# A language-model block on one core: an earlier transposition of the first maxima, and expert rows loaded in halves

## The diff under test

Attention: the first unit's maxima are transposed behind pair 35 in place of pair 42. Three more pairs follow at once, and the last four pairs stand in the score loop, one each ahead of the fourth, seventh, tenth and twelfth group of keys. Router: the steps of the slot computation on VectorE count on one semaphore in place of nine. Its sync engine loads the identity matrix, waits for the scatters, and loads the first pair's rows before the barrier; the other three ring places are loaded behind it. A load of rows is split in two transfers, the normalized half first, with a semaphore each. Experts: of the next pair's five transposed blocks the last stands behind the first of the five down products.

```diff
+    TURN_LEAD = MAX_UNIT + 3
+    CATCH_UP = (3, 6, 9, 11)
...
-            for n in range(-LEAD, 0):
+            for n in range(-LEAD, TURN_LEAD - LEAD):
                 maximum(0, n, 1)
                 maximum(0, n, 0)
             pe.wait_ge(ident_ok, 1)
...
             turn(0, BANKS - 1)
+            for n in range(TURN_LEAD - LEAD, -len(CATCH_UP)):
+                maximum(0, n, 1)
+                maximum(0, n, 0)
             pe.wait_ge(ones_in, 2 * 2 * 16)
...
                 at = PLACES[1 if last else 0]
+                behind = len(CATCH_UP) if first else 0
                 for n in range(0, TILES, QUAD):
                     lu, k = n // PER_UNIT, n // QUAD % KT
+                    if first and n // QUAD in CATCH_UP:
+                        maximum(step, n // 2 - behind, 1)
+                        maximum(step, n // 2 - behind, 0)
+                        behind -= 1
...
                         i = n + 2 * half
+                        m = i // 2 - behind
...
-                                maximum(step, i // 2, 1)
+                                maximum(step, m, 1)
...
+    def load_rows(self, sp, dram, s, k):
+        n = 2 * CAP
+        src = dram["slot_rows"][bass.ds((s * EXPERT_RING + k) * n, n)].rearrange("(p b) r -> p b r", b=n // P)
+        sp.dma_start(self.rows[:, k, :, 0:DM], src[:, :, 0:DM]).then_inc(self.normed_in[k], 16)
+        sp.dma_start(self.rows[:, k, :, DM:ROW], src[:, :, DM:ROW]).then_inc(self.base_in[k], 16)
...
             loops(chunk)
+            sp.dma_start(experts.ident[:], dram["ident"]).then_inc(experts.ident_in, 16)
+            for k in range(CPB):
+                sp.wait_ge(scattered[k], BATCH * CT * 16)
+            experts.load_rows(sp, dram, 0, 0)
             for k in range(CPB):
                 sp.wait_ge(rows_out[k], BATCH * 16)
-                sp.wait_ge(scattered[k], BATCH * CT * 16)
...
-                dve.wait_ge(top_ok, after(b, k))
-                dve.tensor_tensor(is_top[:, k % 2], ps_l[:], wide(top[:, k % 2]), ALU.is_equal).then_inc(is_top_ok, 1)
+                dve.wait_ge(steps_ok, before(b, k, OVER) + TOP)
+                dve.tensor_tensor(is_top[:, k % 2], ps_l[:], wide(top[:, k % 2]), ALU.is_equal).then_inc(steps_ok, 1)
...
-                sp.dma_start(ident[:], dram["ident"]).then_inc(const_in, 16)
-                for k in range(RING):
-                    load_rows(0, k)
...
-                    load_rows(s + 1, k)
-
+                    experts.load_rows(sp, dram, s + 1, k)
+
+                for k in range(1, RING):
+                    experts.load_rows(sp, dram, 0, k)
...
-                def transpose(s, k):
-                    pe.wait_ge(rows_in[k], s * 16 + 16)
-                    for i in range(NB):
+                def transpose(s, k, blocks=range(NB)):
+                    pe.wait_ge(normed_in[k], s * 16 + 16)
+                    for i in blocks:
...
-                    if not (last and k == RING - 1):
-                        transpose(*nxt(s, k))
+                    more = not (last and k == RING - 1)
+                    if more:
+                        transpose(*nxt(s, k), range(NB - 1))
                     pe.wait_ge(down_in[k], s * 32 + 32)
                     for i in range(NB):
                         down(s, k, i)
+                        if i == 0 and more:
+                            transpose(*nxt(s, k), range(NB - 1, NB))
...
-                    dve.wait_ge(rows_in[k], s * 16 + 16)
+                    dve.wait_ge(base_in[k], s * 16 + 16)
```

More of the change, by code:

```diff
@@ L949, in step_of @@
                             if more:
-                                maximum(step, i // 2, 1)
+                                maximum(step, m, 1)
                         if more:
-                            maximum(step, i // 2, 0)
+                            maximum(step, m, 0)
                         score(step, i + 1, at, first)
@@ L1063, in __init__ @@
         self.down = ctx.enter_context(nc.sbuf_tensor("w_down", [P, EXPERT_RING, 2 * FF // P, DM], F32, side="right"))
+        self.rows = ctx.enter_context(nc.sbuf_tensor("rows_d", [P, EXPERT_RING, 2 * CAP // P, ROW], F32, side="right"))
+        self.ident = ctx.enter_context(nc.sbuf_tensor("ident_d", [P, P], F32, side="right"))
+        self.ident_in = sem("ident_in_d")
+        self.normed_in = [sem(f"normed_in_d{i}") for i in range(EXPERT_RING)]
+        self.base_in = [sem(f"base_in_d{i}") for i in range(EXPERT_RING)]
         self.gate_up_in = [sem(f"gate_up_in{i}") for i in range(EXPERT_RING)]
         self.down_in = [sem(f"down_in{i}") for i in range(EXPERT_RING)]
+    def load_rows(self, sp, dram, s, k):
[3 more added lines that the diff above has]
+        sp.dma_start(self.rows[:, k, :, DM:ROW], src[:, :, DM:ROW]).then_inc(self.base_in[k], 16)
     def load(self, sp, dram, s, k):
@@ L1135, in phase_c @@
         logits_ps = sem("logits_ps")
-        top_ok = sem("top_ok")
-        is_top_ok = sem("is_top_ok")
         below_ok = sem("below_ok")
+        steps_ok = sem("steps_ok")
+        TOP, IS_TOP, MARKED, CHOICE, SUM, PLACES, OWN, PLACE, OVER = range(1, 10)
         exp_ok = sem("exp_ok")
-        marked_ok = sem("marked_ok")
-        choice_ok = sem("choice_ok")
         onehot_ok = sem("onehot_ok")
-        sum_ok = sem("sum_ok")
         gate_ok = sem("gate_ok")
@@ L1146, in phase_c @@
         carry_set = sem("carry_set")
-        places_ok = sem("places_ok")
         carry_ok = sem("carry_ok")
-        own_ok = sem("own_ok")
-        place_ok = sem("place_ok")
-        over_ok = sem("over_ok")
         slot_ok = sem("slot_ok")
@@ L1371, in top_logit @@
                 dve.wait_ge(logits_ps, after(b, k))
-                dve.tensor_reduce(top[:, k % 2], ps_l[:], AX.X, ALU.max).then_inc(top_ok, 1)
+                dve.tensor_reduce(top[:, k % 2], ps_l[:], AX.X, ALU.max).then_inc(steps_ok, 1)
             def compare(b, k):
-                dve.wait_ge(top_ok, after(b, k))
-                dve.tensor_tensor(is_top[:, k % 2], ps_l[:], wide(top[:, k % 2]), ALU.is_equal).then_inc(is_top_ok, 1)
+                dve.wait_ge(steps_ok, before(b, k, OVER) + TOP)
+                dve.tensor_tensor(is_top[:, k % 2], ps_l[:], wide(top[:, k % 2]), ALU.is_equal).then_inc(steps_ok, 1)
                 dve.tensor_tensor(below_top[:, k % 2], ps_l[:], wide(top[:, k % 2]), ALU.subtract).then_inc(below_ok, 1)
             def mark(b, k):
-                dve.wait_ge(is_top_ok, after(b, k))
-                dve.scalar_tensor_tensor(marked[:, k % 2], is_top[:, k % 2], -4.0 * EXPERTS, expert_no[:], ALU.mult, ALU.add).then_inc(marked_ok, 1)
+                dve.wait_ge(steps_ok, before(b, k, OVER) + IS_TOP)
+                dve.scalar_tensor_tensor(marked[:, k % 2], is_top[:, k % 2], -4.0 * EXPERTS, expert_no[:], ALU.mult, ALU.add).then_inc(steps_ok, 1)
             def choose(b, k):
-                dve.wait_ge(marked_ok, after(b, k))
-                dve.tensor_reduce(choice[:, k % 2], marked[:, k % 2], AX.X, ALU.min).then_inc(choice_ok, 1)
+                dve.wait_ge(steps_ok, before(b, k, OVER) + MARKED)
+                dve.tensor_reduce(choice[:, k % 2], marked[:, k % 2], AX.X, ALU.min).then_inc(steps_ok, 1)
             def one_hot(b, k):
-                dve.wait_ge(choice_ok, after(b, k))
+                dve.wait_ge(steps_ok, before(b, k, OVER) + CHOICE)
                 dve.tensor_tensor(onehot[:, k % 2], marked[:, k % 2], wide(choice[:, k % 2]), ALU.is_equal).then_inc(onehot_ok, 1)
@@ L1395, in gate @@
                 dve.wait_ge(exp_ok, after(b, k))
-                dve.tensor_reduce(exp_sum[:, k % 2], expd[:, k % 2], AX.X, ALU.add).then_inc(sum_ok, 1)
+                dve.tensor_reduce(exp_sum[:, k % 2], expd[:, k % 2], AX.X, ALU.add).then_inc(steps_ok, 1)
                 dve.wait_ge(token_in[k], b * 16 + 16)
@@ L1399, in gate @@
                 dve.tensor_copy(rows[:, k, :, TOKEN_COL], token_no[:, k]).then_inc(token_ok, 1)
-                dve.wait_ge(sum_ok, after(b, k))
+                dve.wait_ge(steps_ok, before(b, k, OVER) + SUM)
                 dve.reciprocal(rows[:, k, :, GATE_COL:GATE_COL + 1], exp_sum[:, k % 2].rearrange("p (t a) -> p t a", a=1)).then_inc(gate_ok, 1)
@@ L1405, in counts @@
                 old = carry[:, k % 2, :].rearrange("p (a e) -> p a e", a=1).to_broadcast([P, CT, EXPERTS])
-                dve.tensor_tensor(places[:, k % 2], ps_c[:, 0:CT, :], old, ALU.add).then_inc(places_ok, 1)
+                dve.tensor_tensor(places[:, k % 2], ps_c[:, 0:CT, :], old, ALU.add).then_inc(steps_ok, 1)
                 dve.tensor_tensor(carry[:, 1 - k % 2, :], ps_c[:, CT, :], carry[:, k % 2, :], ALU.add).then_inc(carry_ok, 1)
             def own(b, k):
-                dve.wait_ge(places_ok, after(b, k))
-                dve.tensor_tensor(own_place[:, k % 2], places[:, k % 2], onehot[:, k % 2], ALU.mult).then_inc(own_ok, 1)
+                dve.wait_ge(steps_ok, before(b, k, OVER) + PLACES)
```

(25 more changed lines are left out.)

## The program it belongs to

```python
h = take(weight, x)                              # 4 x 2048 x 256
n = layernorm(h)
query, key, value = ...                          # low-rank projections and rotary terms
attn = softmax(einsum('bhqd,bhkd->bhqk', query, key) / scale)
h = h + einsum('bhqk,bhkd->bhqd', attn, value) @ Wo_w + Wo_b
xt = layernorm(h).reshape(8192, 256)
probs = softmax(xt @ w_router)                   # 32 experts
top1, gate = argmax(probs), max(probs)
slot = top1 * 320 + place among the tokens of this expert
g, u = buf @ w_gate, buf @ w_up                  # buf: 32 x 320 x 256, rows by slot
y = (silu(g) * u) @ w_down
h = h + xt + y[slot] * gate                      # nothing from y beyond an expert's 320
```

## Where the time went without the edit

| What | Value |
|---|---|
| median of three runs (lowest to highest) | 3331.83 us (3330.62 to 3333.87) |
| the profiled execution, and its span in the trace | 3335.06 us, 3333.2 us |
| TensorE (PE) busy | 3209.1 us, 96% |
| VectorE (DVE) busy | 2908.3 us, 87% |
| ScalarE (ACT) busy | 2467.4 us, 74% |
| GpSimd (POOL) busy | 568.8 us, 17% |
| mean granted clock of TensorE over the span | 0.982 |
| granted clock, 290 to 330 us and 330 to 360 us | 0.50 and 0.50 |
| granted clock, 360 to 400 us | 0.99 |
| granted clock, 3080 to 3092 us and 3092 to 3333 us | 0.53 and 0.99 |
| PE busy from 3092 to 3333 us | 229.85 of 241 us |

### Profiler output for the unedited kernel

How to read it: one execution, slowest core, us unless ns; L and a number is a source line. 1 busy time by engine, 2 the same in 40 slices (tenths; PEclk the granted TensorE clock), 3 DMA queues, 4 the chain that set the end, 5 groups by cost and what they waited for, 6 DMA issues and landing times. The chain is left out here.

```text
span 3333.2 us, 67582 instructions
## 1 busy us (share of the span) xinstructions
PE 3209.1 (96%) x27520; PEld 1371.5 (41%) x27520; DVE 2908.3 (87%) x3157; ACT 2467.4 (74%) x4578; POOL 568.8 (17%) x752
## 2 busy tenths in 40 slices
PE   7987999999999999999999999999999999986998
PEld 3443333333333333333333333333333333375665
DVE  6889899999999999999999999999999999566222
ACT  3331788888888888888888888888888888943221
POOL 7882000000000000000000000000000000056233
PEclk9997899999999999999999999999999999998999
DMA  6894212221313131313131313122222220168662
GB/s 202 255 298 147 45 58 55 60 59 50 72 37 72 37 72 37 73 39 73 39 72 37 72 43 81 36 73 43 66 45 58 45 83 22 36 219 301 219 233 100
DMA packets 250466, 305.40 MB, mean 92 GB/s; under 512 B 45013, under 2 KB 177662, under 8 KB 244780
## 3 DMA queue, kind: packets, MB, share of 16 engines
q1 hardware_dynamic: 238124, 271.63, 29.2%
q0 software_dynamic: 12032, 29.45, 2.6%
HBM read 165.81 MB, written 139.23 MB: 92 GB/s over the span
## 5 line engine op out<-in xcount | busy, mean ns | idle before, releaser
L1016 DVE TENSOR_REDUCE max_parts<-ps_m 128x2 f32<-128x1024 f32 x2048 | 2486.8, 1223 | 93.5 <-PE ps_m L866 82.5
L1001 ACT ACTIVATE probs<-ps_s 128x512 f32<-128x512 f32 x4096 | 2216.4, 597 | 319.9 <-PE ps_s L897 174.3
L866 PE MATMUL ps_m<-keys,queries 48*128 48x512 f32 x4096 | 1491.8, 455 | 18.2 <-DVE max_parts L1016 18.2
L897 PE MATMUL ps_s<-queries,keys 51*128 51x512 f32 x4096 | 1486.0, 448 | 12.8 <-DMA queries<-neg_rows 3.5
L914 PE MATMUL ps_o<-probs,vals 128*32 128x256 f32 x16384 | 1298.9, 392 | 0.0
L897 PEld LDWEIGHTS ps_s<-queries,keys 51*128 51x128 f32 x4096 | 611.3, 185 | 840.2 <-issue 793.4
L866 PEld LDWEIGHTS ps_m<-keys,queries 48*128 48x128 f32 x4096 | 598.0, 188 | 77.7 <-DVE max_parts L1016 51.2
L914 PEld LDWEIGHTS ps_o<-probs,vals 128*32 128x32 f32 x16384 | 329.7, 108 | 724.7 <-issue 706.5
L822 POOL TENSOR_TENSOR heads_out<-weighted,recip_rows 128x512 f32<-128x512 f32 x63 | 80.8, 1283 | 2150.4 <-DMA recip_rows<-recip_rows_dram 2150.4
L1650 DVE TENSOR_TENSOR hidden<-ps_u,silu 128x320 f32<-128x320 f32 x64 | 31.5, 492 | 133.0 <-PE ps_u L1582 133.0
L1626 ACT ACTIVATE silu<-ps_g 128x320 f32<-128x320 f32 x64 | 28.0, 437 | 147.3 <-PE ps_g L1582 147.3
(11 more groups left out here) (108 smaller groups left out, 1561.7 us busy)
## 6 DMA issues: line engine op xcount, KB each, us to landing
slot_rows<-empty SPq DMA_DIRECT2D x16, 1290.0 KB, 5.3
rows_d<-slot_rows SPq DMA_DIRECT2D x16, 1290.0 KB, 8.2
vext<-val SPq DMA_DIRECT2D x64, 256.0 KB, 5.2
halves_q<-parts SPq DMA_DIRECT2D x64, 256.0 KB, 3.7
halves_k<-parts SPq DMA_DIRECT2D x64, 256.0 KB, 3.1
keys<-halves_k SPq DMA_DIRECT2D x32, 512.0 KB, 7.9
queries<-halves_q SPq DMA_DIRECT2D x128, 128.0 KB, 3.3
vals<-vext SPq DMA_DIRECT2D x32, 512.0 KB, 5.4
```

Of the source, the lines that this page charges most:

```text
L866: mm = pe.matmul(ps_m[m % 2][:, h, :], queries_r[par][rows, qt, p, t * P:(t + 1) * P], keys_r[par][rows, p, c * 512:(c + 1) * 512], start= ...
L897: pe.matmul(ps_s[bank][:], keys_r[par][rows, p, k * P:(k + 1) * P], queries_r[par][rows, qt, p, :], start=True, stop=True).then_inc(scores ...
L1001: act.activation(probs[:, n % RING, :], ps_s[bank][:], ACT.Exp, scale=SCALE).then_inc(probs_ok[bank], 1)
L1016: dve.tensor_reduce(max_parts[:, lu % 2, :, p, t, c], ps_m[m % 2][:], AX.X, ALU.max).then_inc(maxima_ok[m % 2], 1)
```

## Forecast, written ahead of the run

The prediction took TensorE to bound attention's score loop and the expert stage, the latter behind a start waiting for a transfer. Gains of 4.5 + 4 + 3.3 = 11.8 us gave 3320 us, range 3314 to 3326.

## On the chip

New time over old: 0.9965, so close to no change.

The kernel now takes 3316.07 us (median of 8 runs, 3313.58 to 3323.58), against 3330.68 us for the kernel before measured beside it (8 runs, 3325.47 to 3333.87). The ratio is 0.9965, with a 95% interval of 0.9956 to 0.9974: 11.7 us less, 8.7 to 14.6 by the interval. The two medians lie 14.6 us apart, at the edge of the interval, since each kernel's runs spread over 8 to 10 us. Executions of the changed kernel differ by 10 us, in step with the mean granted clock of TensorE: the run of 3313.58 us had 0.987 and the run of 3323.58 us 0.983.

A forecast was written before the change was run, and what follows sets the result against it.

The forecast's parts named there:

- Attention, forecast 4.5 us: Start of attention: transposing behind pair 35 moves everything after it up 6.8 us; less four pairs in the loop, net 4.5 us.
- The step that failed: Start of attention: the 35th pair begins at 323.27, so the transposition comes at about 324.0 instead of 330.78.
- The four pairs moved into the loop: Attention's score loop: a pair's matmul takes 0.40 us at full clock, half beside a score; four pairs cost 1.5 to 3 us.
- The clock, left open in the forecast: Attention: gain is below 4.5 us if the low clock, until about 360 us, ends at the same moment instead of moving along.
- The boundary, forecast 4 us: Router's end to experts: load issued about 3076.5, halves land in 4 to 5 us, not 6.4; TensorE starts 4 us earlier.
- The expert loop, forecast 3.3 us: Expert loop: fifth block behind the first down product has a free bank; of 3.8 us waits over 15 pairs, 3.3 gained.
- Merged semaphores, forecast no effect: Router's slot computation: the merged semaphores change nothing.
- The way to a slower kernel: Expert rows: 1 KB pieces load slowly, second pair stalls about 16 us, time 3336 us; chance of a slower kernel 0.04.

## Review

### Why the prediction was right, and which of its terms were off

**The main cause.** The kernel is 11.7 us faster (8.7 to 14.6) by three gains. The largest is attention's earlier start: with that part alone the kernel took 3324.6 us against 3329.58, 4.7 us less (1.3 to 7.7). The two others show in stretches of the traces: the expert stage's first rows come 3.4 us sooner behind the last scatter, and its loop is 2.5 us shorter. A kernel with everything but attention's part has both in its trace; its time, 3326.34 us against 3329.58, can't be told from no gain. Together that is 10.6 us, inside the interval. That the forecast gains of 4.5, 4 and 3.3 us come to nearly the same, 11.8 us, is partly luck, as the first was too small and the others too large. The median lies another 3.9 us below the forecast 3320 us; the three gains don't explain that, and the 10 us between executions of the changed kernel leave room for it.

**Attention, forecast 4.5 us: right in the sum, with both terms too small.** The transposition of the first maxima was to stand behind the 35th pair and so come 6.8 us earlier. It comes 7.9 us earlier (8.18 us in the traces, of which 0.27 lies ahead of it): seven pairs at 1.13 us. The step that failed was the reading of the row at 323.27 us, which is the 36th pair and not the 35th: from it to the 42nd, at 330.06, seven pairs begin. The 35th in the kernel before, and the 42nd:

```profile
322.15 0.79 PE L866 MATMUL ps_m<-keys,queries 48*128 48x512 f32 x2 [0.59 <-DVE max_parts L1016]
...
330.06 0.79 PE L866 MATMUL ps_m<-keys,queries 48*128 48x512 f32 x2 [0.34 <-DVE max_parts L1016]
```

The four pairs moved into the loop were to cost 1.5 to 3 us, and the sum took some 2.3 of it; they cost about 2.85 us, near the top: 0.42 for the one at low clock (3.44 us from the first sixteen weighted products to the next eight, 3.02 before) and 0.81 for each of three at full clock, twice the 0.40 us of a matmul that the sum started from. The price was taken from TensorE's matmuls alone, while VectorE, which has to reduce each pair, had no slack there (24.92 us busy of the 25 from 337 to 362 us of the changed trace). So 7.9 - 2.85 leaves 5.0 us. Two traces with nearly the same stretch of low clock agree. VectorE's reductions that close the first and the third unit of 32 pairs, first in the kernel before (its second trace), then in the changed kernel:

```profile
319.72 0.22 DVE L1022 TENSOR_REDUCE neg_max<-max_parts 128x16 f32<-128x64 f32 x1
...
403.47 0.22 DVE L1022 TENSOR_REDUCE neg_max<-max_parts 128x16 f32<-128x64 f32 x1
```

```profile
320.47 0.22 DVE L1033 TENSOR_REDUCE neg_max<-max_parts 128x16 f32<-128x64 f32 x1
...
399.57 0.22 DVE L1033 TENSOR_REDUCE neg_max<-max_parts 128x16 f32<-128x64 f32 x1
```

Between them it is 83.75 us before and 79.10 after, 4.65 us less, with 0.9 us more of low clock in the second.

**The clock, left open in the forecast, is not shown to be part of the change.** Behind the first score TensorE needed 26.8 us until its products ran at full speed in the first trace of the kernel before, and 10.5 us in the changed one. That makes some 7 of the 19.2 us between these two traces, as a group of keys takes 2.16 us at the low clock and 1.24 at the full one. But a second trace of the unchanged kernel needed 9.6 us and took 3323.85 us in all, and two other kernels with the late transposition needed 33.3 us (everything but attention's part) and 11.7 (the fifth block's move alone). Keeping the pause ahead of the first score while the transposition stayed early gave 11.6 us. So neither a late score nor the pause brings a late rise by itself. That the early start never brings the rise sooner is not shown: the four traces with it lie between 10.5 and 12.2 us, and the two short ones with the late start are from another chip than three of these. Against a large share speaks the time, since an earlier rise each time would add some 7 us to the 5.0 above, 12 us in all, where attention's part alone gave 4.7 (1.3 to 7.7). What sets the rise stays open.

**The boundary, forecast 4 us: right in kind, somewhat smaller.** From the last scatter to the first transposition four traces with the late load have 12.53, 11.50, 12.14 and 11.80 us, and three with the early halves 8.28, 8.71 and 8.91: 12.0 and 8.6 us on average, 3.4 us less. The load's issue came 2.0 us earlier (5.80 to 3.76 us behind the scatter, forecast 2.1), and TensorE started 1.3 us sooner behind the issue (6.20 to 4.87 us, forecast 1.4 to 2.4). The same load unsplit but early took 5.83 us in its one trace, so about 1 us of that goes with the halving. Counted from the router's first projection, the first transposition came at 157.6 us on average in the four traces and at 154.9 in the three, 2.7 us less: the last scatter itself came 0.6 us later in these.

**The expert loop, forecast 3.3 us: mis-sized, 2.5 us.** The last of the next pair's five transposed blocks was to stand behind the first down product, where its bank is free. The wait of 0.25 us in each of 15 pairs is gone, as forecast, and the eight transpositions of the four other blocks take 0.97 us to the next instruction instead of 1.29 with the wait. The forecast took off 0.5 of the 3.8 us of waits without saying for what; the cut costs more: the row of 40 down products took 4.46 us to the next product in one piece, and 1.01 + 3.60 us in two, 0.15 us more. So a pair gains 0.32 - 0.15 = 0.17 us, and 15 pairs 2.5 us. With this part alone the loop from the second pair's transpositions on was 232.38 us, where the kernel before has 234.89.

**Merged semaphores, forecast no effect: none shown.** The router took 144.4 to 146.8 us with nine semaphores and 145.6 to 147.4 us with one, in four traces each. Its 146.7 us in the changed trace against 144.4 in the first trace before lie within the spread of the unchanged kernel. No kernel had the one semaphore alone, and an effect of a microsecond could hide in this spread.

**The way to a slower kernel did not come.** Rows cut into pieces of about 1 KB were to load so slowly that the second pair stalls for 16 us; TensorE has only one wait for rows in the expert stage, the first.

### What to carry to other kernels

When a stage starts with work of one engine that the next step does not yet need, start the next step's slow chain as soon as its own input is whole and move the rest behind it; but price the moved work in its new place, where the other engine may have no slack. A transposition that waits for a bank can stand behind the first product that doesn't need it, for a small price of its own. Two single traces can differ by more than the change: compare the same stretch in several of them before giving any of it to a cause.

### What had not been expected

**The low clock behind a pause lasts very differently in identical code.** With no pause on TensorE from the first score on, the low clock held for 9.6 us in one execution of the unchanged kernel (on chip 9) and for 26.8 us in another. With everything but attention's part it held for 33.3 us (on chip 12). The windows of granted clock in the unchanged kernel's trace with 9.6 us, and then in that with 26.8 us (us, busy time of PE, PEld, DVE, ACT and POOL, clock, DMA share, GB/s):

```profile
333.60:343.10 9.50, 9.50 (x44) 5.38 (x44) 6.88 (x6) 6.52 (x13) 0.00 (x0) 0.54 0.21 59
343.10:365.00 21.90, 21.90 (x218) 8.21 (x216) 21.72 (x19) 19.45 (x36) 0.88 (x4) 1.00 0.00 1
```

```profile
334.60:360.60 26.00, 25.99 (x136) 10.73 (x136) 16.16 (x14) 15.10 (x28) 0.00 (x0) 0.50 0.08 22
360.60:372.00 11.40, 11.40 (x114) 4.20 (x110) 10.87 (x11) 9.49 (x18) 0.22 (x1) 1.00 0.01 1
```

TensorE was busy all the time in both, at a clock of 0.54 and 0.50 first (the level of 1.2 GHz, in the first with a little past the rise) and 1.00 (2.4 GHz) then. The Trainium skill, TensorE: Matmul & The Clock Gate, Part 1: The HAM clock gate (the "warmup" mystery), says that the low rate is the state by default and that activity releases it. The traces agree as far as the clock is 0.50 through the maxima, where TensorE pauses behind each pair (24.42 us busy of the 35 from 290 to 325 us), and rises in the loop without pauses.

**A pair moved into the loop costs more than its matmuls.** The timeline of the changed kernel around one of the four, TensorE, its weight loads and VectorE:

```profile
339.46 8.22 DVE L1027 TENSOR_REDUCE max_parts<-ps_m 128x2 f32<-128x1024 f32 x7
...
342.31 0.50 PE L899 MATMUL ps_s<-queries,keys 51*128 51x512 f32 x1
342.31 0.72 PE L868 MATMUL ps_m<-keys,queries 48*128 48x512 f32 x2
342.65 0.39 PE L899 MATMUL ps_s<-queries,keys 51*128 51x512 f32 x1
342.97 0.64 PE L916 MATMUL ps_o<-probs,vals 128*32 128x256 f32 x8
343.53 0.18 PEld L868 LDWEIGHTS ps_m<-keys,queries 48*128 48x128 f32 x2 [0.41 <-DVE max_parts L1027]
343.54 0.50 PE L868 MATMUL ps_m<-keys,queries 48*128 48x512 f32 x2
343.88 0.40 PE L899 MATMUL ps_s<-queries,keys 51*128 51x512 f32 x1
344.35 0.19 PEld L868 LDWEIGHTS ps_m<-keys,queries 48*128 48x128 f32 x2 [0.52 <-DVE max_parts L1027]
344.35 0.49 PE L868 MATMUL ps_m<-keys,queries 48*128 48x512 f32 x2
344.69 0.40 PE L899 MATMUL ps_s<-queries,keys 51*128 51x512 f32 x1
345.01 0.64 PE L916 MATMUL ps_o<-probs,vals 128*32 128x256 f32 x8
```

Two scores and a pair usually run two at a time, a score beside one half of the pair: 0.66 us from 342.31 to the products at 342.97. Behind the moved pair, which took 0.34 us, VectorE has reductions back to back (24.92 us of the 25 from 337 to 362 us), the weight load for the next pair waits for it, and score, pair and score run one behind the other: 1.13 us, from 343.88 to 345.01. From products to products it is 2.04 us in place of 1.23, hence the 0.81 us.

**The loop's pace changes between executions.** From the third unit's closing reduction to the last unit's the unchanged kernel took 2468.19 us in one trace (411.98 to 2880.17) and 2464.30 in the other (403.47 to 2867.77), all at full clock. The second of these and the other trace of the same chip (2464.89 us) are the shortest; the six others have 2466.03 to 2468.33 us. So the chip may be the cause; no run was made on it.
